# Order of the last products, means kept as sums, and stores of the last rows in a kernel of four layer-normalised graph layers on eight cores

## What was changed

On PE, `turn_k(1)` goes ahead of `u_product(1, 3)`, and the first half of `u_product(1, 0)` ahead of the language gram; on ACT and DVE the split of the turned K goes ahead of that of the fourth product, and the split of `yt(LANG, 1, 3)` ahead of group 0's third deviation and fourth sum. The four `ku` of group 1 get four banks. ACT's square of the last layer takes the sum with a scale of -N and not a mean that DVE made (the high and low parts of H are scaled by N instead); eps and the scales become biases of Ln and Exp, so ACT's Ln reads the summed squares itself. Row 1's output goes from POOL to ACT, and the last four rows are stored one by one.

```diff
-        neg_mean = sb("neg_mean", [P, NG, 4, G], F32)
+        neg_mean = sb("neg_mean", [P, NG, G], F32)
...
+        LAST = [bank[1], bank[2], bank[6], bank[7]]
-                    ("B", 1): LATE, ("C", 1): LATE, ("K", 0): TWO, ("K", 1): TWO}
+                    ("B", 1): LATE, ("C", 1): LATE, ("K", 0): TWO, ("K", 1): LAST}
...
-            eng.wait_ge(o_dve, 1)
-            eng.wait_ge(o_pool, 3)
-            store(1, slice(0, 2))
-            eng.wait_ge(o_dve, 2)
-            eng.wait_ge(o_act, 3)
-            store(1, slice(2, G))
+            for b, done, count in ((0, o_dve, 1), (1, o_act, 3), (2, o_dve, 2), (3, o_act, 4)):
+                eng.wait_ge(done, count)
+                store(1, slice(b, b + 1))
...
+            u_product(1, 0, range(2))
             grams(LANG, 1)
-            u_product(1, 0, range(2))
+            u_product(1, 0, range(2, T))
             turn_gram(1)
-            u_product(1, 0, range(2, T))
             u_product(1, 1, range(2))
             spread_norm_column(1)
             u_product(1, 1, range(2, T))
             u_product(1, 2)
+            turn_k(1)
             u_product(1, 3)
-            turn_k(1)
...
             def root_of(what, g, some=slice(0, G)):
-                eng.wait_ge(var_ready[g], r_at(what) + 1)
-                src = half_var[:, g, row, some] if row < 4 else sq_h[:, :]
-                eng.activation(ln_v[:, g, row, some], src, ACT.Ln, scale=-2.0).then_inc(act_link, 1)
+                if row < 4:
+                    eng.wait_ge(dev_done[g], row_at(STAGES[row], some.stop - 1) + 1)
+                    eng.activation(ln_v[:, g, row, some], dev_sum[:, g, row, some], ACT.Ln, scale=1.0 / N,
+                                   bias=norm_eps[:, row:row + 1]).then_inc(act_link, 1)
...
+                elif stage == "K":
+                    eng.wait_ge(t_added[g], added_at("K", b) + 1)
+                    src, centre, scale = t_sb[g][:, b, :], t_sum[:, g, 3, b:b + 1], -float(N)
...
             yt_split(LANG, 1, 2)
+            yt_split(LANG, 1, 3)
             deviations("K", 0, 2)
-            yt_split(LANG, 1, 3)
             deviations("K", 0, 3)
...
             u_split(1, 2)
+            turned_split(kt_hi[:, :], "K", 1, K_SCALE)
             u_split(1, 3)
-            turned_split(kt_hi[:, :], "K", 1, K_SCALE)
             deviations("K", 1, 0)
             deviations("K", 1, 1)
+            deviations("K", 1, 2)
             root_of("ln3", 1, HALVES[0])
-            deviations("K", 1, 2)
             deviations("K", 1, 3)
             root_of("ln3 end", 1, HALVES[1])
+            output(1, (1,))
             output(1, (3,), "ln3 end")
...
             yt_rest(LANG, 1, 2)
+            yt_rest(LANG, 1, 3)
             last_sum(0, 3)
-            means("K", 0, 2, 4)
-            yt_rest(LANG, 1, 3)
...
             u_rest(1, 2)
+            kt_rest(1)
             u_rest(1, 3)
-            kt_rest(1)
-
             last_sum(1, 0)
-            means("K", 1, 0, 1)
             last_sum(1, 1)
-            means("K", 1, 1, 2)
             last_sum(1, 2)
-            means("K", 1, 2, 3)
+            last_sum(1, 3)
             variance(3, 1, HALVES[0])
-            last_sum(1, 3)
-            means("K", 1, 3, 4)
             last_norm(1, "ln3", HALVES[0])
...
             output(0, (2, 3))
-            output(1, (1,))
```

More of the change, by code:

```diff
@@ L38, in gnn_kernel @@
     K_SCALE = 2.0 ** 8
+    EPS_OF = [LN_EPS, LN_EPS * W1_SCALE ** 2, LN_EPS * W1_SCALE ** 4, LN_EPS]
+    RSTD_SCALE = [1.0, 1.0, 1.0 / N, float(N)]
     ctx = ExitStack()
@@ L225, in gnn_kernel @@
         unread = sb("unread", [P, G], F32)
+        norm_eps = sb("norm_eps", [P, 4], F32)
+        root_shift = sb("root_shift", [P, 4], F32)
         dcol = sb("dcol", [P, 8, T], F32)
@@ L503, in _ @@
             store(0, slice(0, G))
-            eng.wait_ge(o_dve, 1)
-            eng.wait_ge(o_pool, 3)
-            store(1, slice(0, 2))
-            eng.wait_ge(o_dve, 2)
-            eng.wait_ge(o_act, 3)
-            store(1, slice(2, G))
-            eng.wait_ge(out_sent, 16 * 3)
+            for b, done, count in ((0, o_dve, 1), (1, o_act, 3), (2, o_dve, 2), (3, o_act, 4)):
+                eng.wait_ge(done, count)
+                store(1, slice(b, b + 1))
+            eng.wait_ge(out_sent, 16 * 5)
         @block.tensor
@@ L845, in ku @@
                 eng.wait_ge(wide_used, wide_at("U", g, b) + 1)
-                if b >= 2:
-                    eng.wait_ge(t_added[g], added_at("K", b - 2) + 1)
+                if b >= 2 and g == 0:
+                    eng.wait_ge(t_added[0], added_at("K", b - 2) + 1)
+                elif b == 2:
+                    eng.wait_ge(sum_ready, NG)
+                elif b == 3:
+                    eng.wait_ge(al_scaled, NG)
                 elif g == 0:
@@ L1160, in root_of @@
                 row = ("ln0", "ln1", "ln2", "ln3", "lang").index(what.split()[0])
-                eng.wait_ge(var_ready[g], r_at(what) + 1)
-                src = half_var[:, g, row, some] if row < 4 else sq_h[:, :]
-                eng.activation(ln_v[:, g, row, some], src, ACT.Ln, scale=-2.0).then_inc(act_link, 1)
+                if row < 4:
+                    eng.wait_ge(dev_done[g], row_at(STAGES[row], some.stop - 1) + 1)
+                    eng.activation(ln_v[:, g, row, some], dev_sum[:, g, row, some], ACT.Ln, scale=1.0 / N,
+                                   bias=norm_eps[:, row:row + 1]).then_inc(act_link, 1)
+                    shift = root_shift[:, row:row + 1]
+                else:
+                    eng.wait_ge(var_ready[g], r_at(what) + 1)
+                    eng.activation(ln_v[:, g, row, some], sq_h[:, :], ACT.Ln, scale=-2.0).then_inc(act_link, 1)
+                    shift = 0.0
                 linked[0] += 1
                 eng.wait_ge(act_link, linked[0])
-                eng.activation(r0[:, g, row, some], ln_v[:, g, row, some], ACT.Exp, scale=-0.5).then_inc(r0_ready[g], 1)
+                eng.activation(r0[:, g, row, some], ln_v[:, g, row, some], ACT.Exp, bias=shift,
+                               scale=-0.5).then_inc(r0_ready[g], 1)
             def normalised(dst, g, row, b):
@@ L1184, in deviations @@
             def deviations(stage, g, b):
[L1186 to L1189, removed]
+                n, scale = STAGES.index(stage), 1.0
+                if stage == "A":
+                    eng.wait_ge(mean_done[g], b + 1)
+                    src, centre = t_sb[g][:, b, :], neg_mean[:, g, b:b + 1]
+                elif stage == "K":
+                    eng.wait_ge(t_added[g], added_at("K", b) + 1)
+                    src, centre, scale = t_sb[g][:, b, :], t_sum[:, g, 3, b:b + 1], -float(N)
                 else:
@@ L1195, in deviations @@
                         centre = shifted[:, g, b:b + 1]
-                eng.activation(x_in[g][:, b, :], src, ACT.Square, bias=centre,
+                eng.activation(x_in[g][:, b, :], src, ACT.Square, bias=centre, scale=scale,
                                accum_out=dev_sum[:, g, n, b:b + 1]).then_inc(dev_done[g], 1)
@@ L1217, in ht_split @@
             def ht_split(g, j):
-                turned_split(ht_hi[g][:, j, :], f"H{j}", g, 1.0)
+                turned_split(ht_hi[g][:, j, :], f"H{j}", g, float(N))
             def wide_split(dst, kind, g, j, scale):
@@ L1306, in _ @@
             eng.activation(gate[:, 3:4], gate[:, 1:2], ACT.Exp, scale=-2.0).then_inc(gate_exp, 1)
+            eng.wait_ge(const_set, 6)
             for b in range(G - 1):
@@ L1787, in add_up, with means @@
                                          accum_out=t_sum[:, g, 0, b:b + 1]).then_inc(t_added[g], 1)
[L1789 to L1792, removed]
+            def means(g, first, end):
+                some = slice(first, end)
+                eng.wait_ge(t_added[g], added_at("A", end - 1) + 1)
+                eng.tensor_scalar(neg_mean[:, g, some], t_sum[:, g, 0, some], -1.0 / N, None, ALU.mult, ALU.add,
                                   accum_out=unread[:, 0:1]).then_inc(mean_done[g], end - first)
@@ L1836, in variance, with first_shift, last_shift @@
                 eng.wait_ge(dev_done[g], row_at(STAGES[layer], some.stop - 1) + 1)
[L1837 to L1844, removed]
+                scale = -0.5 / RSTD_SCALE[layer] ** 2
+                eng.tensor_scalar(half_var[:, g, layer, some], dev_sum[:, g, layer, some], scale / N,
+                                  scale * EPS_OF[layer], ALU.mult, ALU.add).then_inc(var_ready[g], 1)
+            def first_shift(g):
+                return eng.tensor_tensor(nmr[:, g, 0, :], neg_mean[:, g, :], rstd[:, g, 0, :], ALU.mult)
+            def last_shift(g, some):
+                return eng.scalar_tensor_tensor(out=nmr[:, g, 3, some], in0=rstd[:, g, 3, some],
+                                                scalar=-1.0 / RSTD_SCALE[3], in1=t_sum[:, g, 3, some],
+                                                op0=ALU.mult, op1=ALU.mult)
             def weights_rest(layer, g, some):
@@ L1857, in first_norm @@
```

(26 more changed lines are left out.)

## The computation

```python
def reference(x, adj, bias0, bias1, bias2, W_lang, W_grav, W_V, W_O, gate_logit, log_sigma):
    x = _layernorm(x + _L0_gnn_ref(x, adj, bias0), axis=-1)       # graph from similarities of all of x, top k kept
    x = _layernorm(x + _L1_gnn_ref(x, adj, adj, bias1), axis=-1)  # einsum('bnf,nm->bmf', x, adj*adj) + bias
    x = _layernorm(x + _L2_gnn_ref(x, adj, adj, bias2), axis=-1)
    x = _layernorm(x + _L3_gnn_ref(x, adj, W_lang, W_grav, W_V, W_O, gate_logit, log_sigma), axis=-1)
    return x                                                      # [64, 128, 512] f32

def _layernorm(x, axis=-1, eps=1e-05):
    m = jnp.mean(x, axis=axis, keepdims=True)
    v = jnp.var(x, axis=axis, keepdims=True)
    return (x - m) / jnp.sqrt(v + eps)

def _L3_gnn_ref(h, causal_mask, W_lang, W_grav, W_V, W_O, gate_logit, log_sigma):   # causal_mask is adj
    z_l, z_g, v = h @ W_lang.T, h @ W_grav.T, h @ W_V.T           # each per graph, [128, 512]
    zn = z_l / jnp.maximum(jnp.linalg.norm(z_l, axis=-1, keepdims=True), EPS)
    A_l = jnp.maximum(jnp.einsum('bnd,bmd->bnm', zn, zn), 0.0) * not_eye
    d2 = jnp.maximum(sq + jnp.swapaxes(sq, -1, -2) - 2.0 * jnp.einsum('bnd,bmd->bnm', z_g, z_g), 0.0)
    A_g = jnp.exp(-d2 / (2.0 * sigma * sigma)) * not_eye
    K_l = _row_stochastic_causal(A_l, causal_mask)
    K_g = _row_stochastic_causal(A_g, causal_mask)
    K = w_l * K_l + (1.0 - w_l) * K_g
    return jnp.einsum('bnd,ed->bne', jnp.einsum('bnm,bmd->bnd', K, v), W_O)
```

## Baseline

| what | value |
| --- | --- |
| time, median of 3 runs (lowest to highest) | 298.07 us (298.07 to 298.17) |
| time of the profiled execution | 297.17 us |
| its span, slowest core (of 8: 293.2 to 295.2) | 295.2 us |
| PE busy | 263.1 us, 89% |
| DVE busy | 224.4 us, 76% |
| ACT busy | 177.5 us, 60% |
| POOL (GpSimd) busy | 140.3 us, 48% |
| PE, DVE, ACT busy in 265 to 270 us | 3.06, 2.94, 2.41 us |
| the same in 280 to 285 us | 3.42, 2.19, 1.08 us |
| the same in 285 to 290 us | 1.93, 4.30, 3.44 us |
| stores of group 1's rows | 2 of 512 KB, 2.7 us to landing (median) |

### Its profile

One profiled execution on the slowest core, in us unless ns is written; L12 is line 12 of the kernel. 1 busy time (PEld: TensorE's weight loads), 2 busy tenths in 40 slices (PEclk: granted clock), 3 DMA queues, 4 the chain that ended last, 5 costly groups with the idle time before them and its releaser, 6 DMA issues.

```text
span 295.2 us, 5764 instructions; the slowest of 8 cores (293.2 to 295.2 us)
## 1 busy us (share of the span) xinstructions
PE 263.1 (89%) x2088; PEld 177.7 (60%) x2088; DVE 224.4 (76%) x584; ACT 177.5 (60%) x382; POOL 140.3 (48%) x194
## 2 busy tenths in 40 slices
PE   0198999999999999999997899988999999997960
PEld 0166777777777778999665455453467544636420
DVE  0589999999999941895897998856984973477864
ACT  1467677667766694961769567755964522433443
POOL 3239678767775797717876962252001130014001
PEclk9999999999999999999999999999999999999996
DMA  7999665455544223006100000000000000000403
GB/s 178 324 276 253 195 214 211 142 162 209 194 152 143 63 90 136 3 0 227 63 1 2 1 2 0 1 2 0 1 2 0 2 0 0 2 0 2 142 1 142
DMA packets 7436, 26.13 MB, mean 89 GB/s; under 512 B 880, under 2 KB 1008, under 8 KB 5360
## 3 DMA queue, kind: packets, MB, share of 16 engines
q1 hardware_dynamic: 7408, 25.76, 26.8%
HBM read 23.66 MB, written 2.10 MB: 87 GB/s over the span
## 4 chain that ended last, share of the span: by engine, by line
PE 67%; DVE 18%; ACT 7%; DMA 3%; issue 3%; POOL 1%; DVEq 0%
PE bank L538 12%; PE bank L530 9%; PE bank L517 8%; PE bank L519 7%; PE bank L518 7%; PE bank L540 7%; PE bank L543 7%; PE bank L541 5%; DMA h_sb<-x_turned 3%; DVE arena L1891 2%; ACT arena L1196 1%; POOL y_f L2177 1%; ACT arena L1223 1%; DVE arena L1883 1%; ACT ws_hi L1069 1%
## 5 line engine op out<-in xcount | busy, mean ns | idle before, releaser
L538 PE MATMUL bank<-arena 128*128 128x512 f16 (+3 forms) x256 | 70.7, 302 | 0.6 <-DVE arena L1436 0.6
L530 PE MATMUL bank<-ident,y_f 128*128 128x128 f32 x256 | 40.1, 283 | 14.5 <-POOL y_f L2177 14.5
L540 PE MATMUL bank<-arena 128*128 128x384 f16 (+1 forms) x192 | 52.7, 274 | 0.0
L543 PE MATMUL bank<-arena 128*128 128x384 f16 (+1 forms) x192 | 52.7, 274 | 0.0
L541 PE MATMUL bank<-arena 128*128 128x128 f16 x256 | 49.6, 220 | 0.0
L1407 DVE TENSOR_REDUCE ss<-t_sb 128x8 f32<-128x1024 f32 x32 | 38.7, 1213 | 11.3 <-ACT t_sb L983 9.8
L1436 DVE TENSOR_TENSOR arena<-bank,arena 128x512 f16<-128x512 f32 x64 | 42.6, 683 | 5.3 <-ACT arena L994 5.3
L994 ACT ACTIVATE arena<-bank 128x512 f16<-128x512 f32 x64 | 38.0, 593 | 10.1 <-PE bank L530 10.0
L530 PEld LDWEIGHTS bank<-ident,y_f 128*128 128x128 f32 x256 | 31.0, 145 | 15.3 <-issue 13.5
L517 PE MATMUL bank<-arena 128*128 128x512 f16 (+1 forms) x100 | 31.2, 328 | 2.7 <-DVE arena L1883 1.6
L541 PEld LDWEIGHTS bank<-arena 128*128 128x128 f16 x256 | 25.2, 98 | 12.9 <-issue 0.7
(11 more groups left out here) (306 smaller groups left out, 652.4 us busy)
## 6 DMA issues: line engine op xcount, KB each, us to landing
h_sb<-x_turned SPq DMA_DIRECT2D x4, 1024.0 KB, 7.7
o_sb<-x_turned SPq DMA_DIRECT2D x3, 1024.0 KB, 6.9
t<-x_turned SPq DMA_DIRECT2D x3, 1024.0 KB, 5.7
wg_both<-x_turned SPq DMA_DIRECT2D x3, 1024.0 KB, 4.8
wl_both<-x_turned SPq DMA_DIRECT2D x3, 1024.0 KB, 4.9
arena<-x_own SPq DMA_DIRECT2D x2, 1024.0 KB, 7.5
o_sb<-L_gnn_W_grav SPq DMA_DIRECT2D x1, 1024.0 KB, 5.3
t<-L_gnn_W_lang SPq DMA_DIRECT2D x1, 1024.0 KB, 6.5
```

Source lines behind the costliest of these rows:

```text
L530: last = eng.transpose(XT_BANK[n % len(XT_BANK)][:, c], xn_f[:, b, c], ident[:, :])
L538: last = eng.matmul(S_BANK[t][:, r], hi[:, c], hi[:, r], start=first, stop=False)
L540: eng.matmul(S_BANK[t][:, off], hi[:, c], lo[:, off], start=False, stop=False)
L543: last = eng.matmul(S_BANK[t][:, off], lo[:, c], hi[:, off], start=False, stop=False)
```

## A guess before measuring

One chain through PE, DVE and ACT was taken to set the end of the last 30 us. Terms 0.5 + 0.9 + 0.5 + 0.2 = 2.1 us, less 0.3, gave 1.8 us: 296.3 us, range 295.5 to 297.6.

## Timing with the edit

Change in run time: -1.8%.

| | before | after |
| --- | --- | --- |
| time, median | 298.07 us | 292.66 us |
| ratio to before, 95% interval | | 0.9821 (0.9802 to 0.984) |
| profiled execution, its span | 297.17, 295.2 us | 292.76, 291.0 us |
| spans of the 8 cores | 293.2 to 295.2 us | 288.7 to 291.0 us |
| PE, DVE, ACT, POOL busy | 263.1, 224.4, 177.5, 140.3 us | 261.5, 222.9, 179.4, 139.6 us |

One execution of the kernel after, 332.58 us long with one die at a lower clock, is in the median of 292.66 us and in none of the ratios. The kernel is 5.3 us faster (1 - 0.9821, of 298.07 us; 4.8 to 5.9 us by the interval), three times the forecast 1.8 us. The busy times hardly moved. This is part 1 and the clock of part 2 of the page of the kernel after.

A forecast was written before the change was run, and what follows sets the result against it.

The forecast's parts named there:

- K's early turn: Before the first ku: turning K ahead of the fourth product removes 1.58 us idle; about 0.9 us reaches the fourth sum.
- the idle moved by the half product: At the spread of the norms: PE, lacking the moved half, idles about 1.5 us instead of 0.29.
- The bound: Last 30 us: one chain sets the end, from language gram, norms and K through four ku to the last norm.
- The gram: Language gram: with the split first it starts some 0.6 us earlier, a head start giving about 0.5 us.
- The moved half product gains nothing: Half product put ahead of the language gram: fits into PE's idle there, but is missing later, so nothing is gained.
- The means: Last sums on DVE: about 0.1 us faster each without means; ACT's deviations, 0.9 us a row, let little count.
- the prediction's way to a slower kernel: Group 0's delayed sums and norm precede the gram's norms on DVE, delaying spread and K over 2 us: 298.9 us.
- Ln in the last norm: Behind the last deviation: Ln no longer waits for the 0.59 us half variance, slowed by POOL's output; gains 0.5 us.
- The stores: Program end: the last store carries one row for two, perhaps 0.3 us less, partly queued; 0.2 us in the sum.
- The 0.3 us taken off for shifted waits: Whole forecast: 0.3 us subtracted from the summed 2.1 us for shifted waits, leaving 1.8 us.

## Afterwards

### Why the prediction was wrong

The prediction was right in direction and wrong in size: 1.8 us forecast, 5.3 us measured (4.8 to 5.9), outside its range of 0.5 to 2.6 us. It placed the early split, K's early turn and the idle moved by the half product rightly; it left out what Ln gains in the earlier norms and what the clock costs the other cores, priced the means far too low, and put its gain in the last norm down to the wrong part.

**The main cause.** More waits left one chain of PE, DVE and ACT than the prediction had costed, and a fall of TensorE's clock no longer occurs. The chain, counted from ACT's table load in the middle of the program to the end, went from 134.66 to 130.84 us on the same core: 3.8 us. By the two timelines it is made of 0.59 us from Ln no longer waiting for DVE in the layer norms ahead of the last stage, 0.53 us from the early split ahead of the language gram, 0.29 us from a shorter DVE operation between the gram and the spread of the norms, 1.16 us from K's early turn, 0.83 us from the faster sums of the last four rows, 0.08 us between the fourth sum and the last output, and 0.34 us behind the last output. Three parts were undone one at a time in the changed kernel, and the chain grew by 1.2 us (K turned late), 1.0 us (DVE makes the means of the last layer) and 0.5 us (Ln behind DVE's half variance). On top of that, some of the 8 cores lost 1.4 us more in the kernel before, by the clock, and the slowest core is the metric.

Step by step:

- **The bound.** That the gram, the norms, K, the four last products and the last norm form one chain that sets the end was right. That nothing outside the last 30 us would move was the first failure: Ln now reads the summed squares in every layer norm, not only in the last. ACT no longer waits for a place in DVE's list, and by the gravity distances of group 1 the kernel was already 0.59 us ahead. With Ln on the half variance again they came 0.7 us later. The diff showed it; the prediction costed Ln only at the end.
- **The gram.** A head start of 0.5 us was forecast from the early split. By the timelines it was 0.53 us (1.12 us at the gram, 0.59 of them there before); this was not tried by itself.
- **The moved half product gains nothing.** Right for an undisturbed core: moved alone in the kernel before, it left every point of the chain within 0.05 us. Wrong for the slowest core: behind PE's 1.94 us of idle ahead of the gram the granted clock fell from 1.00 to 0.50 (2.4 to 1.2 GHz) for 3.4 us on 3 of 8 cores, the gram took 1.6 us longer, and those cores ended some 1.4 us later. Alone, the half product made the kernel 0.8 us faster (ratio 0.9973, 0.9959 to 0.9986), because the clock no longer fell there on any of the 8 profiled cores; mean clocks of 0.988 or less went from 104 of 136 cores to 6 of 72. In the changed kernel the early split shortens the idle to 1.42 us even without the half product, and there too no core's clock fell. The page that was read was that of a core without the fall; a core's mean clock of 0.985 against 0.990 was the only sign of it in the table of cores. In the Trainium skill, the page TensorE: Matmul & The Clock Gate, section What's actually happening, says that a gate passes the array full or half clock by how busy PE has been recently; by that rule, the trace agrees: 0.50 or 1.00 are the levels seen, 12 against 22 of the gram's matmuls per us.
- **K's early turn.** The 1.58 us of idle ahead of the first of the four last products was forecast to give 0.9 us, since DVE's split of the fourth product U stands ahead of the first sum. It gave 1.2 us, by the kernel with it undone and (1.16 us) by the kernel with it alone. The mechanism was right, the term too small by 0.3 us.
- **The means.** That the last sums would follow each other 0.1 us faster each, and that little of it would count, failed. From the first to the fourth sum it was 2.66 us before and 1.83 us after, 0.28 us for each step. With the means back on DVE the chain was 1.0 us longer: 0.6 us in the sums, of which ACT's pace gave 0.2 us back, and 0.5 us earlier, in group 0. There a mean made for two rows at once starts ACT's deviation late, DVE's half variance waits for that in order, and the norms of the language gram stand behind it in DVE's list. The kernel before did not lose this half us, as its later gram left DVE idle for 0.58 us ahead of those norms; it is what the earlier gram would have lost with the means in place. So this part does not add up with the 0.53 us of the early split. The same queue, holding up the spread by over 2 us, was the prediction's way to a slower kernel (298.9 us, for which no sum was given); it held up nothing, as in the changed kernel DVE begins the language norms 0.03 us behind ACT's copy of the gram.
- **DVE and POOL.** The first operation of the language norms on DVE (two operands of 128x512) took 0.98 us before, with POOL's outputs of group 0 beginning 0.32 us ahead of it; after, DVE began first and took 0.69 us, while POOL's tiny first instruction took 0.63 instead of 0.19 us. On the cores of the kernel before whose clock fell, the same operation came 1.6 us later, behind both outputs of POOL, and took 0.69 us. The difference is 0.29 us on the chain, in no term of the prediction. The page SBUF — State Buffer of the Trainium skill, section Who interferes with whom, says that issue order decides who of the two blocks; the trace agrees, with these numbers.
- **Ln in the last norm.** 0.5 us was forecast for no longer waiting for a half variance of 0.59 us. From the end of ACT's last deviation to the end of the last output it was 2.72 us before and 2.28 us after, 0.44 us less; but ACT's deviations now lag behind the faster sums (the last one ends 2.34 us behind the start of the fourth sum, where it was 1.97), so that from the fourth sum to the last output only 0.08 us was gained. Nor does the 0.44 us come from Ln: the kernel with the wait for the half variance put back ended its chain 0.5 us later, 0.7 us of loss from the earlier norms and 0.15 us gained back at the end. There the half variance took only 0.17 us, since POOL's output was gone from beside it; by the traces it was the move of row 1's output to ACT that took the 0.4 us away, which was not tried alone. The direct Ln and Exp read their biases from a tile and take 0.29 us each instead of 0.20.
- **The stores.** 0.2 us stood in the sum for storing the last rows one by one; from the end of the last output to the end of the span it was 3.18 us before and 2.84 us after. This was not tried by itself.
- **The 0.3 us taken off for shifted waits** had no row behind it, and the traces show no such loss outside the terms above.

**What stays open.** 3.8 us of chain and 0.8 us for the clock make 4.6 us; measured were 5.3 us, interval 4.8 to 5.9. The changed kernel with only the half product moved back had the same chain (130.8 to 131.0 us on all cores) and measured 4.5 us less than the kernel before (3.9 to 5.1). So some 0.5 us of the 5.3 is likely the spread between executions: the front part of the program takes 157.3 to 160.6 us by core, and the clock can also fall at another place (between 160 and 170 us, on one core each of four of the profiled kernels, the kernel before among them, worth 1.7 us). This was not separated. The four banks of the last products were not tried alone either; in the kernel before DVE had no idle time between the sums that they could have taken away.

### What to carry to other kernels

Where the time is that of the slowest core, look at the granted clock of every core through the stage that is changed, not at the page of one core: a short idle of PE that costs nothing by itself can halve its clock behind it on some of the cores, and work moved into the idle is then worth more than the chain says. Follow each edited helper through all its callers; the wait for a small DVE step that was taken out of the last norm was also taken out of the earlier ones, and only there did it count. In an engine's ordered list, a small wait for another engine is charged to everything that stands behind it as soon as that is ready to run: with the means on DVE group 0's norm held up group 1's language norms by 0.5 us once the gram came early, and by nothing before.

### What the runs showed of the hardware

- The clock fell behind 1.94 us of PE idle on 8 of 16 cores, and behind 0.12 to 1.42 us on none of 48, in the same program stage; on the cores where it fell it was 1.00 for the first 0.3 to 1.1 us of the gram and then 0.50 for 3.4 us.
- A tiny POOL instruction (one column) took 0.63 us instead of 0.19 when it began 0.12 us behind a DVE operation with two operands of 128x512; when POOL was first, the DVE operation took 0.98 instead of 0.69 us.
- ACT's Ln and Exp on 2 or 4 columns took 0.28 to 0.33 us with a bias from a tile and 0.19 to 0.23 us without.
